# Layer 1 of a graph network: the records of the first 36 edge chunks get windows of their own, and their rows are picked on chip

## The diff under test

The 157 chunks are split. The first 36 (`BLOCKED_CHUNKS` = 12 x 3) are "blocked": three consecutive chunks are one window. Because the edges are sorted by `dst`, the 3840 edges of a window lie in few consecutive nodes; `win_base` is the first one's node rounded down to 128, and all must lie within three blocks of 128 nodes (`BLOCKS`) from there, within the first 26 node tiles (`HELD_TILES`).

- **Lists and flags.** DVE works out the 12 window starts (`win_first`, `win_tile`, spread over the partitions by one more PE matmul) and the worst overrun (`spread_over`), which goes into `crowd` later.
- **`place`.** Each bucket's region is now 12 static sets of 128 slots and a dense rest of 27 tiles. A chunk starts at the larger of where the last one ended (`reached`) and its window's start (`start`). That is three dependent steps per chunk in place of two, with reads and writes of a column that is picked at run time.
- **Layer 1.** A bucket is three parts r (`PARTS`), each of 9 dense tiles (`PT`) and 4 windows (`PW`). Dense tiles are handled as before, gathered by POOL, in three groups of three tiles. Windows are handled without POOL: the first 26 x 128 rows of `h1_table` are loaded once and split into three bf16 numbers each (`held`). PE spreads a window's `dst` numbers over the partitions (`spread_nodes`, 2 matmuls per window), DVE compares them with the node numbers of the three blocks (`match`, one operation per part), PE multiplies the resulting 0/1 matrices by the held rows (`pick_rows`, three matmuls of 384 columns per window, at an address from a register), DVE adds the three parts of each row (`add_parts`, one reduction per window). ACT makes the windows' weight matrices (`weigh_windows`: Abs, Relu, scaled copy), and PE sums them (`sum_windows`).
- Dense buffers are three deep. A window's records are loaded with a pattern of 8-byte pieces (`load_windows`), a bucket ahead.

The core of the diff:

```diff
-HALF_TILES = 17
+BLOCKED = 12
+PER_WINDOW = 3
+DENSE_TILES = 27
+BLOCKS = 3
+HELD_TILES = 26
...
-    REGION = CAP + CELL + 8
+    REGION = BLOCKED * P + DENSE + CELL + 4
...
-                        nc.vector.tensor_scalar(at_cell[q.h][:, :], run[:, :], float(CAP),
-                                                region[:, 0:1], ALU.min, ALU.add).then_inc(cell_ready, 1)
-                        nc.vector.tensor_tensor(run[:, :], run[:, :], in_cell[q.h][:, :], ALU.add)\
-                            .then_inc(run_ready, 1)
+                        here = bass.ds(q.c, 1)
+                        nc.vector.tensor_tensor(place_at[:, :], reached[:, here], start[:, here], ALU.max)\
+                            .then_inc(place_found, 1)
+                        dve.wait_ge(place_found, q.c + 1)
+                        nc.vector.tensor_scalar(at_cell[q.h][:, :], place_at[:, :],
+                                                float(REGIONS * REGION - CELL), None, ALU.min)\
+                            .then_inc(cell_ready, 1)
+                        nc.vector.tensor_tensor(reached[:, bass.ds(q.c + 1, 1)], place_at[:, :],
+                                                in_cell[q.h][:, :], ALU.add).then_inc(run_ready, 1)
...
+                        sp.dma_start(
+                            win_record[q.h][:, :, :],
+                            sorted_table[bass.ds(q.c * REGION, BLOCKED * P), :]
+                            .rearrange("(j p) w -> p j w", p=P)).then_inc(win_record_in[q.h], 16)
...
+                        for r in range(PARTS):
+                            gate(pool, unpacked, step(q, r) + 1, pool_passed)
+                            gate(pool, dense_summed, step(q, r) - PARTS + 1, pool_passed)
+                            for j in range(PT):
+                                pool.indirect_dma_start(
+                                    h_row[r][:, j, 0:F], None, h1_table,
+                                    bass.IndirectOffsetOnAxis(ap=at_dst[r][:, j:j + 1], axis=0),
+                                ).then_inc(rows_in[r][j // SUB], 16)
...
+                    def weigh_windows(q, r):
...
+                        act.wait_ge(win_unpacked, q.c + 1)
+                        for j in range(PW):
+                            last = nc.scalar.activation(apart[:, j, :], iota_f[:, :], ACT.Abs,
+                                                        bias=neg_lo[q.h][:, r * PW + j:r * PW + j + 1])
+                        last.then_inc(win_apart, 1)
+                        act.wait_ge(win_apart, n + 1)
+                        nc.scalar.activation(equal[:, :, :], apart[:, :, :], ACT.Relu,
+                                             bias=one_c[:, 0:1], scale=-1.0).then_inc(win_equal, 1)
+                        act.wait_ge(win_equal, n + 1)
+                        after(act, win_summed, n - 1)
+                        for j in range(PW):
+                            last = nc.scalar.activation(
+                                win_same[e][:, j, :], equal[:, j, :], ACT.Copy,
+                                scale=win_record[q.h][:, r * PW + j, 1:2])
+                        last.then_inc(win_same_ready, 1)
...
+                    def spread_nodes(q, r):
...
+                        pe.wait_ge(win_unpacked, q.c + 1)
+                        after(pe, pick_ready, n - 1)
+                        for j in range(PW):
+                            at = slice(r * PW + j, r * PW + j + 1)
+                            nc.tensor.matmul(sp_[e][:, j, :], in_tile[q.h][:, at].to_broadcast([P, P]),
+                                             ident_b[:, :], start=True, stop=False)
+                            last = nc.tensor.matmul(sp_[e][:, j, :], of_tile[q.h][:, at].to_broadcast([P, P]),
+                                                    ident_b[:, :], start=False, stop=True)
+                        last.then_inc(spread, 1)
+                    def pick_rows(q, r, j):
...
+                        tile = pe.value_load(win_tile[0:1, r * PW + j:r * PW + j + 1], min_val=0,
+                                             max_val=HELD_TILES - BLOCKS)
+                        if j == 0:
+                            pe.wait_ge(pick_ready, n + 1)
+                        after(pe, reduced, PW * n + j - 1)
+                        for i in range(BLOCKS):
+                            last = nc.tensor.matmul(
+                                pw[j % 2][:, :, :].rearrange("p s f -> p (s f)"), pick[e][:, j, i, :],
+                                held[:, bass.ds(tile + i, 1), :, :].rearrange("p t s f -> p (t s f)"),
+                                start=(i == 0), stop=(i == BLOCKS - 1))
+                        last.then_inc(picked, 1)
...
+                        for r in range(PARTS):
+                            pick_rows(q, r, 0)
+                            pick_rows(q, r, 1)
+                            sum_dense(q, r, 0)
+                            pick_rows(q, r, 2)
+                            sum_dense(q, r, 1)
+                            pick_rows(q, r, 3)
+                            sum_dense(q, r, 2)
+                            spread_nodes(*later(q, r))
+                            sum_windows(q, r)
...
+                    def match(q, r):
...
+                        dve.wait_ge(spread, n + 1)
+                        after(dve, picked, PW * (n - 1))
+                        nc.vector.tensor_tensor(
+                            pick[e][:, :, :, :],
+                            sp_[e][:, :, :].unsqueeze(2).to_broadcast([P, PW, BLOCKS, P]),
+                            node_f[:, :].unsqueeze(1).unsqueeze(3).to_broadcast([P, PW, BLOCKS, P]),
+                            ALU.is_equal).then_inc(pick_ready, 1)
+                    def add_parts(q, r, j):
...
+                        dve.wait_ge(picked, PW * n + j + 1)
+                        nc.vector.tensor_reduce(win_row[e][:, j, 0:F],
+                                                pw[j % 2][:, :, :].rearrange("p s f -> p f s"),
+                                                axis=AX.X, op=ALU.add).then_inc(reduced, 1)
...
+                        for r in range(PARTS):
+                            if not outside(q):
+                                add_parts(q, r, 0)
+                                add_parts(q, r, 1)
+                            spread_weights(*later(q, r), 0)
+                            if not outside(q):
+                                add_parts(q, r, 2)
+                            spread_weights(*later(q, r), 1)
+                            if not outside(q):
+                                add_parts(q, r, 3)
+                            spread_weights(*later(q, r), 2)
+                            match(*later(q, r))
+                            unpack(q.back(-1), r)
+                            if r == 0:
+                                sum_up(q.back(1))
+                                unpack_windows(q.back(-1))
+                            if r == 1:
+                                norm(q.back(1))
```

More of the change, by code:

```diff
@@ L558, in _ @@
                 pe.wait_ge(first_ready, 1)
+                nc.tensor.matmul(pb_win[:, :], ones[:, :], win_first_f[:, :], start=True, stop=True)
                 nc.tensor.matmul(pb[:, :], ones[:, :], first[:, :], start=True, stop=True)\
@@ L983, in _ @@
                     chain = Chain(dve, end_step)
-                    for held, value in ((ones_b, 1.0), (one_c, 1.0), (slot_max, 0.0), (run, 0.0),
+                    for held, value in ((ones_b, 1.0), (one_c, 1.0), (slot_max, 0.0), (reached, 0.0), (start, 0.0),
                                         (in_cell[0], 0.0), (in_cell[1], 0.0)):
@@ L2072, in resnorm_gnn @@
-                lo = [tensor(ctx, f"g_lo{h}", [P, BT]) for h in range(2)]
-                at_dst = [tensor(ctx, f"g_at_dst{h}", [P, BT], I32) for h in range(2)]
-                h_row = [tensor(ctx, f"g_h_row{h}", [P, BT, F + 1]) for h in range(2)]
-                same = [tensor(ctx, f"g_same{h}", [P, BT, BUCKET]) for h in range(2)]
+                assert PT * PARTS == DENSE_TILES and PW * PARTS == BLOCKED and SUB * 3 == PT and PW == 4
+                record = [tensor(ctx, f"g_record{r}", [P, PT, 2]) for r in range(PARTS)]
@@ new lines, in resnorm_gnn @@
+                held = tensor(ctx, "g_held", [P, HELD_TILES, 3, F], BF16)
+                pick = [tensor(ctx, f"g_pick{e}", [P, PW, BLOCKS, P], BF16) for e in range(2)]
+                win_row = [tensor(ctx, f"g_win_row{e}", [P, PW, F + 1]) for e in range(2)]
+                apart = tensor(ctx, "g_apart", [P, PW, BUCKET], BF16)
+                equal = tensor(ctx, "g_equal", [P, PW, BUCKET], BF16)
+                win_same = [tensor(ctx, f"g_win_same{e}", [P, PW, BUCKET]) for e in range(2)]
@@ L2130, in buckets @@
                             body(Quad(2 * m + h, h))
-                    for c in range(end, NB + 3):
+                    for c in range(end, NB + 2):
                         body(Quad(c, c % 2))
@@ new lines, in sum_dense @@
```

(46 more changed lines are left out.)

288 lines of the change are left out of this document (208 added, 80 removed).

## What the kernel has to compute

```python
def _L1_gnn_ref(x, W, b, edge_index, edge_weight):
    row, col = (edge_index[0], edge_index[1])
    deg = segment_sum(edge_weight, row, n_node)
    deg = where(deg < 0.5, deg + 1.0, deg)
    w = edge_weight / deg[row]
    h = relu(x @ W.T + b)
    return segment_sum(w[:, None] * h[col], row, n_node)
...
x = _layernorm(x + _L0_gnn_ref(...))
x = _layernorm(x + _L1_gnn_ref(x, W, b, edge_index, edge_weight))
```

## Baseline

| | us |
|---|---|
| median of 3 runs | 5179.13 (5174.02 to 5181.08) |
| the profiled execution | 5165.81 |
| its span, first to last instruction | 5164.1 |
| of it layer 1, first gather to last gather's end | 3052.19 to 5147.94 |
| busy in the span: PE, DVE, ACT, POOL | 3404.1, 3119.2, 1526.2, 3392.2 |

### Its profile

How to read it: one execution, slowest core, us unless ns; L and a number is a source line. 1 busy time by engine, 2 the same in 40 slices (tenths; PEclk the granted TensorE clock), 3 DMA queues, 4 the chain that set the end, 5 groups by cost and what they waited for, 6 DMA issues and landing times. The chain is left out here.

```text
span 5164.1 us, 87939 instructions
## 1 busy us (share of the span) xinstructions
PE 3404.1 (66%) x21754; PEld 2934.1 (57%) x21755; DVE 3119.2 (60%) x9027; ACT 1526.2 (30%) x4303; POOL 3392.2 (66%) x3492
## 2 busy tenths in 40 slices
PE   5677777777777539999918865555555555555555
PEld 3455555555555438888817755555555555555555
DVE  3888888888888798888766653333333333333332
ACT  3455555555555435555504420000000000000000
POOL 2777777777777636666500037777777777777776
PEclk8788888888888769999959987777777777777777
DMA  4343434434434337777773422222222222222221
GB/s 129 113 110 108 110 109 109 111 108 108 111 108 109 93 90 204 204 206 203 194 228 124 130 86 58 59 59 59 59 59 60 59 58 60 59 59 59 59 60 52
DMA packets 419507, 535.02 MB, mean 104 GB/s; under 512 B 186917, under 2 KB 312433, under 8 KB 419447
## 3 DMA queue, kind: packets, MB, share of 16 engines
q0 software_dynamic: 111408, 227.67, 18.4%
q1 hardware_dynamic: 270918, 272.21, 17.3%
q10 hardware_dynamic: 37121, 34.46, 2.1%
HBM read 365.54 MB, written 168.49 MB: 103 GB/s over the span
## 5 line engine op out<-in xcount | busy, mean ns | idle before, releaser
L2172 POOL DMA_INDIRECT g_h_row<-h_table,g_at_dst x1666 | 1588.4, 953 | 511.0 <-issue 503.4
L2218 PE MATMUL g_ps<-g_h_row,g_same 128*128 128x129 f32 x6664 | 1212.0, 361 | 896.6 <-DMA g_h_row<-h_table,g_at_dst 896.6
L2218 PEld LDWEIGHTS g_ps<-g_h_row,g_same 128*128 128x128 f32 x6664 | 1150.2, 271 | 958.6 <-DMA g_h_row<-h_table,g_at_dst 683.5
L788 POOL DMA_INDIRECT w_src_row<-node_table,w_at_src x1099 | 1112.8, 1013 | 339.4 <-issue 279.8
L1464 POOL DMA_INDIRECT w_row_in<-node_table,w_at_late x471 | 473.3, 1005 | 291.5 <-issue 163.9
L1450 PE MATMUL w_pw<-w_weighed,w_row_in 128*128 128x224 f32 x3140 | 631.5, 356 | 48.7 <-DMA w_row_in<-gathered 38.0
L2241 DVE TENSOR_SCALAR g_code_i<-g_record 128x17 int32<-128x17 f32 x98 | 18.4, 188 | 1061.7 <-DMA g_h_row<-h_table,g_at_dst 1059.7
L1450 PEld LDWEIGHTS w_pw<-w_weighed,w_row_in 128*128 128x128 f32 x3140 | 586.7, 190 | 97.3 <-issue 92.3
L2186 ACT ACTIVATE g_ydev<-g_ydev 128x2 f32<-128x2 f32 (+2 forms) x50 | 10.0, 203 | 2100.4 <-DVE g_ydev L2290 2100.4
L2255 DVE TENSOR_SCALAR g_same<-g_iota_f,g_lo,g_record 128x256 f32<-128x256 f32 x1666 | 552.8, 408 | 103.8 <-PE g_ps L2218 103.7
L899 PE MATMUL w_pr<-ident_b,w_slots 128*56 128x128 bf16 x1570 | 167.9, 247 | 493.0 <-ACT w_apart L841 456.7
(11 more groups left out here) (267 smaller groups left out, 4364.8 us busy)
## 6 DMA issues: line engine op xcount, KB each, us to landing
gathered<-w_src_row SPq DMA_DIRECT2D x157, 462.0 KB
w_row_in<-gathered SPq DMA_DIRECT2D x157, 462.0 KB
aggT<-w_total SPq DMA_DIRECT2D x157, 224.0 KB
g_h_row<-h_table,g_at_dst POOLq DMA_INDIRECT x1666, 2.5
aggT<-w_zeros ACTq DMA_DIRECT2D x157, 159.5 KB
a_in<-aggT SPq DMA_DIRECT2D x50, 500.0 KB, 5.6
a_again<-aggT SPq DMA_DIRECT2D x24, 1024.0 KB, 6.8
w_src_row<-node_table,w_at_src POOLq DMA_INDIRECT x1099
```

The source lines that it names most:

```text
L788: pool.indirect_dma_start(src_row[q.h][:, k, :], None, node_table, bass.IndirectOffsetOnAxis(ap=at_src[q.h][:, k:k + 1], axis=0),).then_in ...
L2172: pool.indirect_dma_start(h_row[s][:, j, 0:F], None, h1_table, bass.IndirectOffsetOnAxis(ap=at_dst[s][:, j:j + 1], axis=0),).then_inc(rows ...
L2218: last = nc.tensor.matmul(ps[q.h][t][:, :], same[s][:, j, t * P:(t + 1) * P], h_row[s][:, j, :], start=(s == 0 and j == 0), stop=(s == 1 a ...
```

## A guess before measuring

POOL's queue of layer 1 gathers, 1.258 us each, was taken as the bound: span 5164.1 - 431.5 (343 gathers fewer) + 8 + 5 = 4745.6, plus 15 to the runs' median: 4761 us; range 4715 to 4910.

## Measured

| us | before | after |
|---|---|---|
| median of the runs | 5180.1 (5174.02 to 5181.48) | 4764.43 (4755.37 to 4773.2) |
| the profiled execution, its span | 5165.81, 5164.1 | 4773.2, 4771.5 |
| layer 1, its first gather to its last gather's end | 2095.75 | 1671.15 |

The ratio is 0.92, with an interval of 0.9181 to 0.9218: faster by 416 us, where the prediction had 4761 against 5179. All medians and ratios here are of executions in the fast state; one of the twelve of e3 took 7310 us in the slow one and is left out.

The account below looks back on a forecast made before the run.

Parts of the forecast that it names:

- the gathers' price: Layer 1: each gather keeps 1.258 us although DVE gets busier; bounds -24 to +75 us on 1323 gathers.
- start of the stage: Layer 1's start: window records, held-table loads and splits cost +8 us, including a stall of about 4; bounds 3 to 30.
- flags and set-up: Before the first branch and around the chunk pass: small added DVE operations and set-up cost +5 us (3 to 8).
- `place`: Chunk pass: the third operation and wait, about 0.35 us in 157 chunks, hidden by POOL: 0, without cover 55.
- PE's term: PE's work per layer 1 bucket: 19.5 us at 2.4 GHz, 37.2 at 1.2; some 22 expected, beneath POOL's 34.0.
- The turn: Layer 1's PE-DVE hand-over of spread, match and picks per part: 7.3 us at 2.4 GHz, 12.4 at 1.2; POOL 11.3.
- The clock: PE's granted clock in layer 1: 0.75 before, 0.85 or more expected because the new stage is denser for PE.
- first rival: Layer 1: PE and DVE passing work to and fro exceeds POOL's part at 1.2 GHz, 4923 to 5099 us; chance 0.14.
- DVE's term: DVE's work per layer 1 bucket: 29.4 us, 87% of POOL's 34.0, so hidden beneath the gathers.
- second rival: Layer 1: DVE's reductions cost 1.314 us each, DVE needs 38.0 per bucket, +196 us, 4957; chance 0.05.
- third rival: Layer 1: gathers wait out DVE's every `match` and reduction, 12.7 us per bucket, +622 us, 5383; chance 0.03.
- The branch: Rival that records don't fit the windows, so the other branch runs with 1570 gathers, 1975 us plus sums, slower; chance 0.02.

Follow-up runs that it names:

- e3: The kernel before with only the new three-step `place` put in: 5185.5 us against 5180.8, ratio 1.0009.
- e1: Free run: the changed kernel gathering only 9 of each bucket's 27 dense tiles, the others left zero, all other work kept: 4564.4 us, ratio 0.8814.
- e11: e1's kernel with the next part's spread and match moved from a part's end to its first third: 4430.1 us, ratio 0.8556.
- e12: The changed kernel, all 27 tiles gathered, with the next part's spread and match moved to a part's first third: 4750.9 us, ratio 0.9177.
- e6: The changed kernel with PE adding the three bf16 parts in nine 128-column matmuls and ACT copying, without DVE's reduction: 4863.7 us, ratio 0.9397.
- e5: The changed kernel with one unused DVE subtraction of 1664 SBUF elements added behind `match` in each part: 4903.2 us, ratio 0.947.
- e10: e7's kernel with the next part's spread and match moved from a part's end to its first third: 4709.5 us, ratio 0.9098.
- e7: The changed kernel with 16 windows and 24 gathered tiles per bucket, in four parts: 4855.4 us, ratio 0.9379.
- e8: e10's kernel with e6's nine narrow matmuls per window, the picked row copied by ACT: 5048.7 us, ratio 0.9757.

## Review

### Why the prediction was right, point by point

The difference of the two profiled spans, by stages:

| step | forecast | measured |
|---|---|---|
| 343 gathers fewer | -431.5 | -431.5 by count |
| the gathers' price | 0 (-24 to +75) | 1.263 for 1.258: +6.9, 4.8 of it four long gathers at the start |
| start of the stage | +8 | first gather +1.9; no stall; with the long gathers 6.7 |
| end of the stage | 0 | +1.9 |
| flags and set-up | +5 | +2.2 at the first scatter (1.8 at POOL's reduction) |
| `place` | 0 (55 without cover) | +4.6 from the first to the last scatter; e3 +4.7 |
| stages with unchanged code | 0 | +21.4 |
| sum | -418.5 | -392.6 |

- **The bound and the gain.** Right. The queue of gathers is the chain after as before, at the same beat of 0.94 and 0.30, and e1, e11 and e12 show that nothing else was late: the move that took 134 us from the free run took about 14 from the whole.
- **Unchanged stages.** 20.5 of the 21.4 us lie in layer 0's sums, 689.9 us from the first to the last `w_total` before and 710.4 after. In the eleven kernels of the experiments, with the same code there, it took 698 to 705 us, in e3 699.3. So these two executions look like the ends of a spread, and most of the 20.5 is not the change's price; with one trace of each kernel, a price of some us there is not excluded. The medians, 416 us apart, show the forecast's 418.5 better than the two profiles do.
- **PE's term was mis-sized by two.** The earlier trace rows has 6664 matmuls where the code has 49 x 34 x 2 = 3332: one fp32 matmul of the source is recorded as two. The prediction divided 2.95 us by 24 records and then multiplied by the 78 matmuls of the source, 9.6 us for 19.2. The row of 16 in 2.00 us gives 0.25 each, 19.5 a bucket; with picks of 0.66 and the spreads 27.3 were busy, not 19.5. The turn went with it: 18 x 0.25 + 12 x 0.19 + 1.0 + 1.84 = 9.6 in place of 7.3, and e1 shows 29.8 / 3 = 9.9. The error stayed hidden, as POOL needs 11.3 a part; but the room was 4.2 us a bucket, not the 12 to 14.5 that the turn and PE's sum left; only DVE's sum, with 4.6, had it about right, and for another reason.
- **The clock** made up for it: 1.00, where 0.85 was expected. So it is in part luck that the time came out as forecast: halving PE's work and expecting too low a clock are errors that offset each other, to some 22 us against 27.3, and POOL's 34.0 covered what was left. The first rival was therefore dearer than stated. 12 records took 2.94 us at the lower clock (e6) and 1.58 at the higher; times 1.86, PE's 27.3 would be some 51 us a bucket, an estimate from these rows, over the 42.8 of before. By this estimate the change would have lost, while the prediction put 0.14 on a case that ended as a smaller gain. No run had PE at that clock throughout, so this is not shown.
- **DVE's term:** 29.4 forecast, 26.2 measured; reductions 0.553 (0.6 taken), `match` 1.757 (1.84), so the second rival fell with its price of 1.314. ACT 13.6, under the 20.
- **Reading the tile number on PE:** "issue" before picks is 63.4 us for 588, 0.11 each, between the bounds 0 and 0.29, and beneath POOL's queue.
- **`place`** was put at 0 and cost about 5 us (e3): the gathers hide most of it, not all.
- **The third rival** is refuted for the operations that it named, and true of the change's four splits. In the changed kernel 234 gathers between 3110 and 4760 us began while a `match` ran, and the longest took 0.96 us (one is shown at 3086.32); 175 began in a reduction, the longest 0.97. In e5 148 began in a split and took 1.90 in the mean. The Trainium skill (SBUF — State Buffer, "Who interferes with whom") names, beside the two-port modes, VectorE instructions with two SBUF inputs as in contention with a GpSimd instruction that reads SBUF; the long gathers of e5 agree, at 1.62 and 2.34 us.
- **The branch** was taken.

On the third rival the prediction was right for a weaker reason than the trace held. Its gather of 0.95 began 0.55 us before DVE's read of PSUM, and a gather that begins first keeps its time (3810.25 in e5). Its gather of 1.40 began before the operation printed beside it, in a cast, and ended 0.82 us after that cast (141.38 after 140.56), so two inputs are not the only case:

```profile
139.58 0.98 DVE L999 CAST w_bucket<-w_bucket_i 128x1570 bf16<-128x1570 int32 x1
```

The gathers that began in one of the weights' operations (L2505, one input of 256 elements in SBUF) took up to 1.14 in the changed kernel; and in the chunk pass before, 158 that began in a product of two SBUF inputs (`w_vals`, 560 elements) took 1.23 in the mean, which is part of the 1.015 of the earlier trace rows.

### What to carry to other kernels

Count records against the source before a duration is divided: 6664 records for 3332 matmuls halved a term that decided the margin. A bound that is hidden has to be freed to be measured; a kernel with a third of the gathers told in one run what lies beneath, and with e11 beside it, whether an order of work or the work itself is next. And an order that costs nothing under one bound (e12) is worth 146 us under the next (e10 against e7).

### What had not been expected of the hardware

- A gather that starts while DVE subtracts two SBUF inputs of 1664 elements ends 0.82 us after DVE does: 3090.12 after 3089.30, 3093.65 after 3092.84, and in e5 3813.13 after 3812.30, 3823.34 after 3822.52. One that started 0.17 us before DVE (3810.25) kept its 0.95.
- Nine bf16 matmuls of 128 columns took 1.28 us after a wait and mostly 0.67 to 0.80 without one in e6, but 1.07 in the median without one in e8; three of 384, the same columns, took 0.66 in both cases (changed kernel).
